# A four-layer gated block: idle products at the front, and a rearranged last layer

## The chip, the cores and the metric

The kernel runs on one core of a Trainium2 chip. The metric is the device time of one execution in microseconds (us). The engines are named as in the profile: PE is TensorE (matrix products; PEld its weight loads), DVE is VectorE, ACT is ScalarE, POOL is GpSimd, SP is SyncE.

## The reference, cut to what matters

Inputs are x of 2 x 512 tokens by 128 features and a context of 2 x 77 tokens. Four layers follow one another. Each does x = x + tanh(g) * attention(layernorm(x), context) and then x = x + tanh(g') * ffn(layernorm(x)). Everything is float32 unless a layer quantises. What is computed in the layers that the change touches:

```python
# layer 0: attention with one head over 77 keys, then an FFN of 128 -> 512 -> 128 in quantised floats
q = lin(lin(y, hW, hb), qW, qb); k, v = lin(c, kW, kb), lin(c, vW, vb)
x = x + tanh(g_xattn[0]) * lin(softmax(q k^T / sqrt(128)) v + q, oW, ob)
# layer 1: attention with 16 heads on exp(+-z) feature maps (its first scores come straight after layer 0)
# layer 3, FFN: 8-bit quantisation with one scale for the whole tensor
def quant_act(x):
    s = maximum(max(x), 1e-8) / 255
    return clip(round(x / s), 0, 255) * s, s
def quant_linear(x, w, b):     # the weights are quantised by row: scales s_w
    xq, s_in = quant_act(x)
    bq = round(b / (s_in * s_w)) * (s_in * s_w)
    return einsum('btd,fd->btf', xq, wq) + bq
h = relu(quant_linear(y, w1, b1))     # y = layernorm(x); 128 -> 512
x = x + tanh(g_ffn[3]) * quant_linear(h, w2, b2)      # 512 -> 128
```

The two max(x) run over all 1024 tokens and all features, so each is a full stop: nothing can be quantised until the last element is known.

## The kernel before, in words

The 1024 tokens are 8 tiles of 128 rows (NT), four (TPB) to each batch element b. x lives as [128 rows, 8 tiles, 128 features]. Every engine has its own program in the block, written out by hand; the only order between engines is that of counted semaphores, and each engine takes its own instructions strictly as written. A stage is mostly done twice, for b = 0 and b = 1, and engines hand over by b.

The normalisation ahead of each part is: DVE statistics of four tiles (bn_stats L1289, bn_aggr L1300), POOL's add and power for 1/sqrt(var + eps) (rstds, L381 and L382), DVE's y = (x - mean) * rstd by tile (norm_y, L1306), PE's four transposes (norm_T, L524), ACT's copy to yT (L1033).

PE's helper mm (L501) issues one product; in float32 it becomes two MATMUL instructions in the trace. keep_warm(n, spare) issues n products of the identity with itself, 128 columns each, into a bank that nobody reads: work with no result. I call them idle products below. They stand ahead of a wait, and PE can't take the instructions behind them until they are done. The kernel before has them in many places, but in none of prep0, att0 and ffn0 and at none of the first places of head_att(0) (in queries and ahead of its wait for kblk they stand for k == 1 alone), nor behind the last product of att3.

Front, in PE's order: prep0 (weights folded from pack_a, which SP's first DMA brings), norm_T(0), att0 (queries, scores, context1, transposes of the probabilities, products with v, the output projection, context2), norm_T(1), ffn0 (8 products of 512 columns with four value blocks between, then 32 products in 8-bit floats), head_att(0) (norm_T(2) for b = 0, its queries, the scores of tile 0, norm_T(2) for b = 1, its queries, and then tile by tile).

End: moe(1), 43 idle products, att3, norm_T(7), ffn3. In att3 DVE has for each b the statistics, the o3 product (L1712), the new x (L1719) and the statistics of layer norm 7; then norm_y(7, b) and a maximum over y (L1727) for both b, and gm. spread_max brings the largest of the 128 partitions to all of them in two hops: PE transposes the column gm (L975), DVE takes the maximum on one partition (L1734), PE multiplies it by a row of ones, DVE makes scale and reciprocal of it (L1736, L1737). ffn3: quantised(b) on DVE is three instructions (L1744 to L1746); five small ones give the scaled bias (semaphore sc1); PE's 4 products of 512 columns for each b; ACT's relu of each (L1242), DVE's maximum of each (L1759), spread_max(1); seven small DVE instructions (L1764 to L1770) give the scales of the last product, two of them turned into rows by PE and evicted by DVE (rowb, L1780); ACT scales and rounds 8 chunks of 128 x 512 (L1248), DVE clips each to bf16 (h3b, L1775); PE's 32 products into two banks (e3), tile by tile, each over four chunks; POOL adds the bias row to x (biased, L494); for each b DVE multiplies by the scale row and adds (two L1283), and SP stores that half of the output (L357).

## Time and profile before

| what | value |
|---|---|
| median of 3 runs | 394.62 us (393.81, 394.62, 396.89) |
| the profiled execution | 391.95 us |
| its span in the profile | 390.1 us |
| PE busy (matmul instructions) | 323.3 us, 83% |
| DVE busy | 237.9 us, 61% |
| ACT busy | 150.9 us, 39% |
| POOL busy | 158.1 us, 41% |

The profiled execution took 391.95 us, of which the span from its first to its last instruction is 390.1 us, so 1.85 us lie around it. The other runs are of executions without the profiler; they spread over 3.1 us. All positions in time below are microseconds from the start of the span. [...]

### The profile page before, as it was taken

To read this page: it belongs to the slowest core of one execution; us is meant where nothing else is said; L and a number is where in the kernel's file an instruction comes from. 1 tells how busy PE (TensorE), PEld (TensorE's weight loads), DVE (VectorE), ACT (ScalarE), POOL (GpSimd) and SP (SyncE) were. 2 spreads that over 40 slices of the span, in tenths; PEclk is the share of its full clock that TensorE was granted. 3 is DMA by queue.
4 is the path that set the end of the run, shared out by engine and by line. 5 is a ranking of instruction groups with operands and counts; after the bars stand their busy time and mean duration, and the time that the engine had idled before them with its cause. 6 is when DMAs were issued, how large, how long until landed. Compare 5 with 4: busy or idle time off the path is not lost.

```text
span 390.1 us, 7290 instructions
## 1 busy us (share of the span) xinstructions
PE 323.3 (83%) x2531; PEld 260.5 (67%) x2531; DVE 237.9 (61%) x736; ACT 150.9 (39%) x343; POOL 158.1 (41%) x183
## 2 busy tenths in 40 slices
PE   4969489997786999999999899789799989982633
PEld 3544336876685899999995477669576679961213
DVE  4573756997576155553357999764233234679876
ACT  3514227877312223232411687712054430330361
POOL 3349331333302477767314233340537752434002
PEclk9997959999998899999999999758699999997556
DMA  7990000000121777777240000000021212000001
GB/s 264 428 386 2 0 0 2 1 3 3 44 66 54 243 226 233 232 239 222 96 124 2 0 2 2 2 29 29 27 24 53 54 37 69 0 2 1 0 0 54
DMA packets 17991, 31.69 MB, mean 81 GB/s; under 512 B 2402, under 2 KB 9572, under 8 KB 17316
## 3 DMA queue, kind: packets, MB, share of 16 engines
q1 hardware_dynamic: 15524, 26.24, 19.9%
q0 software_dynamic: 2432, 4.99, 4.9%
q8 instruction: 21, 0.34, 0.4%
q14 instruction: 14, 0.11, 0.1%
HBM read 26.63 MB, written 4.59 MB: 80 GB/s over the span
## 4 chain that ended last, share of the span: by engine, by line
PE 48%; DVE 29%; issue 10%; POOL 5%; DMA 4%; ACT 4%; DVEq 0%; POOLq 0%; ACTq 0%; SPq 0%
PE bank L501 41%; DVE arena L1283 6%; DVE mx L1392 5%; PE bank L524 3%; POOL result_rows L449 2%; DVE stats L1289 2%; POOL arena L434 2%; DMA arena<-token_rows,row_from 2%; DVE y L1306 2%; PE bank L695 1%; DVE hmx L1759 1%; DVE x L1413 1%; PE bank L824 1%; ACT arena L1116 1%; DMA pack_a_sb<-pack_a 1%
## 5 line engine op out<-in xcount | busy, mean ns | idle before, releaser
L501 PE MATMUL bank<-pack_a_sb 128*128 128x128 f32 x420 | 57.0, 294 | 7.5 <-DMA pack_a_sb<-pack_a 4.2
L501 PEld LDWEIGHTS bank<-pack_a_sb 128*128 128x128 f32 x420 | 54.1, 208 | 8.2 <-DMA pack_a_sb<-pack_a 4.2
L1283 DVE TENSOR_TENSOR arena<-arena,bank 128x512 f32<-128x512 f32 (+1 forms) x38 | 23.6, 620 | 55.8 <-PE bank L501 54.9
L434 POOL DMA_INDIRECT arena<-token_rows,row_from x38 | 37.1, 977 | 40.5 <-DVE row_from L1527 29.5
L413 POOL TENSOR_TENSOR arena<-arena 128x512 f16<-128x512 f32 (+1 forms) x32 | 28.6, 916 | 60.3 <-ACT arena L1131 60.3
L449 POOL DMA_INDIRECT result_rows<-arena,row_to x38 | 37.6, 990 | 33.8 <-DVE arena L1555 28.4
L501 PE MATMUL bank<-kblk,arena 128*128 128x385 f32 (+3 forms) x112 | 40.0, 494 | 1.4 <-ACT arena L1100 0.9
L1182 ACT ACTIVATE arena<-bank 128x512 f32<-128x512 f32 (+1 forms) x38 | 20.7, 545 | 47.9 <-PE bank L501 47.9
L501 PE MATMUL bank<-d_sb,arena 128*128 (+1 forms) x274 | 37.2, 276 | 1.8 <-DVE arena L1555 1.8
L1033 ACT ACTIVATE yT<-bank 128x512 f32<-128x512 f32 x16 | 9.6, 598 | 67.8 <-PE bank L524 67.8
L501 PEld LDWEIGHTS bank<-d_sb,arena 128*128 128x128 f32 (+1 forms) x274 | 33.6, 192 | 2.7 <-issue 2.7
L1392 DVE TENSOR_REDUCE mx<-bank 128x5 f32<-128x385 f32 (+1 forms) x48 | 27.6, 575 | 8.4 <-PE bank L501 8.3
L524 PE MATMUL bank<-pack_a_sb,y 128*128 128x128 f32 x64 | 15.6, 373 | 18.3 <-DVE y L1306 16.2
L1116 ACT ACTIVATE arena<-arena 128x385 f32<-128x385 f32 (+1 forms) x48 | 26.0, 545 | 10.0 <-DVE arena L1283 8.3
L501 PEld LDWEIGHTS bank<-kblk,arena 128*128 128x128 f32 x112 | 19.8, 199 | 14.8 <-issue 9.0
L1283 DVE TENSOR_TENSOR arena<-bank,mx 128x385 f32<-128x385 f32 (+1 forms) x48 | 28.1, 585 | 1.6
L501 PE MATMUL bank<-arena,g_ring 128*128 128x128 f32 x184 | 25.3, 282 | 0.8 <-ACT arena L1176 0.7
L1126 ACT ACTIVATE arena<-bank 128x512 f16<-128x512 f32 (+1 forms) x48 | 24.9, 518 | 2.7 <-PE bank L695 2.6
L524 PEld LDWEIGHTS bank<-pack_a_sb,y 128*128 128x128 f32 x64 | 10.4, 172 | 23.3 <-issue 17.5
L1176 ACT ACTIVATE arena<-bank 128x128 f32<-128x128 f32 x38 | 10.6, 278 | 36.2 <-PE bank L824 36.2
L501 PE MATMUL bank<-arena,u_ring 128*128 128x128 f32 x184 | 24.3, 275 | 0.0
L501 PEld LDWEIGHTS bank<-arena,g_ring 128*128 128x128 f32 x184 | 23.1, 197 | 1.5 <-ACT arena L1176 1.3
(267 smaller groups left out, 602.0 us busy)
## 6 DMA issues: line engine op xcount, KB each, us to landing
g_ring<-gate SPq DMA_DIRECT2D x23, 256.0 KB
u_ring<-up SPq DMA_DIRECT2D x23, 256.0 KB
d_sb<-down SPq DMA_DIRECT2D x1, 2048.0 KB, 14.5
d_sb<-down SPq DMA_DIRECT2D x1, 1536.0 KB, 23.0
token_rows<-y SPq DMA_DIRECT2D x6, 256.0 KB, 2.2
g_sb<-gate SPq DMA_DIRECT2D x1, 1408.0 KB, 17.1
u_sb<-up SPq DMA_DIRECT2D x1, 1408.0 KB, 19.8
pack_d_sb<-pack_d SPq DMA_DIRECT2D x1, 1175.0 KB, 9.2
```

Source lines behind the costliest of these rows:

```text
L413: pool.tensor_tensor(prT[:, t % 2, 1, c0 * P:c1 * P], prF[:, c0 * P:c1 * P], prT[:, t % 2, 0, c0 * P:c1 * P], ALU.subtract)\
L434: pool.indirect_dma_start(xsl[:, s % XR, :], None, token_rows[k], row_of(row_from, s))\
L449: pool.indirect_dma_start(result_rows[k], row_of(row_to, s), ysl[:, s % YR, :], None)\
L501: return pe.matmul(o, lhsT=l, rhs=r, start=start, stop=stop, skip_group_check=True)
L524: ins = pe.transpose(ps[:, t * P:t * P + P], y[:, TPB * b + t, :], ident)
L1033: act.activation(yT[:, b, :], bank[yT_bank(l)][:, :], ACT.Copy).then_inc(sem("yT"), 1)
L1116: act.activation(pr[:, t % 2, h0 * CTX:h1 * CTX], sh[:, h0:h1, :] .rearrange("p h k -> p (h k)"), ACT.Exp, scale=scale).then_inc(sem("pr"), 1)
L1126: act.activation(prT[:, t % 2, 0, c0 * P:c1 * P], bank[2 + j][:, 0:(c1 - c0) * P], ACT.Copy)\
L1176: act.activation(xslT[:, odd, :], bank[0][:, 0:P], ACT.Copy).then_inc(sem("xslT"), 1)
L1182: act.activation(sg[:, odd, 0:F], bank[4 + 2 * odd][:, 0:F], ACT.Silu).then_inc(sem("sg"), 1)
L1283: return dve.tensor_tensor(o, a, b, op)
L1392: link(dve.tensor_reduce(mx[:, t % 2, h0:h1], s_ps, AX.X, ALU.max))
```

## The change

1. Front. 64 idle products are added on PE: 8 at the very start, on a tile of zeros that POOL now writes first of all (it is 128 x 128 now, and PE waits for it); 1 in prep0, 4 ahead of norm_T(0), 2 + 2 + 2 in att0's queries and scores, 5 behind context1, 2 ahead of the second transposes, 2 ahead of the output projection, 10 behind context2, 2 ahead of ffn0, 18 ahead of norm_T(2), 3 in queries and 3 ahead of the wait for kblk.
2. att3. The product with the row db moves from dense(b) to the place of 6 idle products ahead of q3T.
3. Maximum of the last layer norm. DVE takes the maximum of x by row and tile (xtop, 1024 elements of each partition), and from it (max x - mean) * rstd and gm. y itself is made by ACT (Identity with scale rstd and bias -mean * rstd, which DVE's negated(b) gives); POOL's norm(7, b) comes between the two q3_rstd.
4. PE at the end: 25 idle products, norm_T(7) for b = 0, 12 idle, spread_max(0), norm_T(7) for b = 1, 4 idle; 12 idle ahead of spread_max(1) and 4 behind it. 57 in all.
5. spread_max in one hop: one product of the column gm, repeated 128 times by a stride of zero, with the identity gives all 128 values on each partition; DVE takes the maximum there. The reciprocal itself releases ACT.
6. Scales. fb1 and fb2 over the weight scales, and the weight scale times tanh(g), are made long before (prep3). sc1's five instructions become three, those of the last product three, and the rows come from the same kind of product, evicted by ACT between its second and third chunk.
7. Chunks. DVE scales and rounds chunk 3 of b = 0 itself; ACT has seven. PE's last products run by chunk (3, 0, 1, 2 for b = 0), not by tile.
8. Last sum. DVE multiplies both halves by the scale row; POOL adds x for b = 0 (final0), DVE for b = 1 (final1); SP waits for these.

```diff
...
             for b in range(B):
-                sp.wait_ge(sem("x_done"), 7 * B + b + 1)
+                sp.wait_ge(sem(f"final{b}"), 1)
...
         def _(pool):
+            pool.memset(zeros[:, :], 0.0).then_inc(sem("zeros"), 1)
...
-            pool.memset(zeros[:, :], 0.0).then_inc(sem("zeros"), 1)
...
                     rstds(rsq[:, TPB * b:TPB * b + TPB], mvq[:, TPB * b:TPB * b + TPB, 1], eps6, "q3_rstd")
+                    if k == 1:
+                        norm(7, (b,))
...
                     gated_bias(6, "beta", 3)
-            norm(7)
...
                     .then_inc(sem("biased"), 1)
+            pool.wait_ge(sem("biased"), 1)
+            pool.wait_ge(sem("e3m"), 1)
+            pool.tensor_tensor(xs[8][:, 0:TPB, :], e3[:, 0:TPB, :], xb[:, 0:TPB, :], ALU.add)\
+                .then_inc(sem("final0"), 1)
...
             def mm(o, l, r, start=True, stop=True):
...
-            def keep_warm(n, spare):
+            def keep_warm(n, spare, idle=ident):
...
                 for _ in range(n):
-                    mm(bank[spare][:, 0:P], ident, ident)
+                    mm(bank[spare][:, 0:P], idle, idle)
...
             def norm_T(l, batches=range(B)):
...
             def prep0():
+                pe.wait_ge(sem("zeros"), 1)
+                keep_warm(8, 7, zeros[:, :])
...
                 mm(bank[2][:, 0:B * CTX], w("cWT"), ctxT).then_inc(sem("prep0_ps"), 1)
+                keep_warm(1, 7)
...
             def att0():
...
                 for b in range(B):
+                    keep_warm(2 - 2 * b, 7)
...
                 for b in range(B):
+                    keep_warm(2, 7)
...
                 context1()
-                for b in range(B):
+                keep_warm(5, 3)
+                for b in range(B):
+                    if b:
+                        keep_warm(2, 1)
...
                 for b in range(B):
+                    if b == 0:
+                        keep_warm(2, 1)
...
                 context2()
+                keep_warm(10, 3)
...
             def ffn0():
...
                 def queries(b):
-                    if k == 1 and b == 0:
+                    if b == 0:
...
+                if k == 0:
+                    keep_warm(18, 4)
...
                 queries(0)
-                if k == 1:
-                    keep_warm(3, 4)
+                keep_warm(3, 4)
...
                     ins.then_inc(sem("q3T_ps"), 1)
-                    keep_warm(6, 7)
+                    mm(bank[1 + b][:, :], ones[0:1, :], along(row("db")[0:1, :], TPB), stop=False)
...
                 def dense(b):
-                    mm(bank[1 + b][:, :], ones[0:1, :], along(row("db")[0:1, :], TPB), stop=False)
...
             def spread_max(n):
...
                 pe.wait_ge(sem("gm"), n + 1)
-                pe.transpose(bank[7][0:1, 0:P], gm[:, n:n + 1], ident).then_inc(sem("gmT_ps"), 1)
-                pe.wait_ge(sem("gmr"), n + 1)
-                mm(bank[7][:, P:P + 1], ones[0:1, :], gmr[0:1, n:n + 1]).then_inc(sem("gmb_ps"), 1)
+                mm(bank[7][:, 0:P], gm[:, n:n + 1].to_broadcast([P, P]), ident).then_inc(sem("gmb_ps"), 1)
...
             def ffn3():
+                keep_warm(25, 5)
+                norm_T(7, (0,))
+                keep_warm(12, 5)
                 spread_max(0)
+                norm_T(7, (1,))
+                keep_warm(4, 5)
...
                         mm(bank[1 + c][:, :], f1qT[:, c, :], yqb[:, b, :]).then_inc(sem("h3_ps"), 1)
+                keep_warm(12, 5)
                 spread_max(1)
-                for n in range(2):
-                    pe.wait_ge(sem("rowd"), n + 1)
-                    mm(bank[0][:, n * P:n * P + P], ones, rowd[:, n, :]).then_inc(sem("rowb_ps"), 1)
-                for b in range(B):
-                    for t in range(TPB):
-                        for c in range(4):
-                            pe.wait_ge(sem("h3b"), 4 * b + c + 1)
+                keep_warm(4, 2)
+                pe.wait_ge(sem("rowc"), 1)
+                for j in range(2):
+                    ins = mm(bank[0][:, j * P:j * P + P], sx[:, 9 + j:10 + j].to_broadcast([P, P]), ident)
+                ins.then_inc(sem("rowb_ps"), 1)
+                for b in range(B):
+                    for n, c in enumerate((3, 0, 1, 2) if b == 0 else range(4)):
+                        pe.wait_ge(sem("h3b"), 4 * b + n + 1)
+                        for t in range(TPB):
                             ins = mm(bank[5 + b][:, t * P:t * P + P], h3b[:, c, b, t * P:t * P + P],
-                                     f2qT[:, c, :], start=c == 0, stop=c == 3)
+                                     f2qT[:, c, :], start=n == 0 and t == 0, stop=n == 3 and t == TPB - 1)
...
             prep0()
+            keep_warm(4, 7)
...
             norm_T(1)
+            keep_warm(2, 2)
...
             att3()
-            norm_T(7)
...
                     act.activation(a3T[:, b, :], bank[3 + b][:, :], ACT.Copy).then_inc(sem("a3T"), 1)
+                for b in range(B):
+                    act.wait_ge(sem("nmr"), B + b + 1)
+                    for t in range(TPB):
+                        i = TPB * b + t
+                        act.activation(y[:, i, :], xs[7][:, i, :], ACT.Identity, bias=nmr[:, i:i + 1],
+                                       scale=rstd[:, i:i + 1]).then_inc(sem("y"), 1)
+                    norm_T(7, (b,))
...
             def ffn3():
...
                     for c in range(4):
-                        act.activation(h3[:, c, b, :], h3[:, c, b, :], ACT.Copy, bias=ROUND, scale=sx[:, 6:7])\
-                            .then_inc(sem("h3r"), 1)
+                        if b == 0 and c == 2:
+                            act.wait_ge(sem("rowb_ps"), 1)
+                            act.activation(rowb[:, :, :].rearrange("p n d -> p (n d)"), bank[0][:, 0:2 * P], ACT.Copy)\
+                                .then_inc(sem("rowb"), 1)
+                        if b == 1 or c < 3:
+                            act.activation(h3[:, c, b, :], h3[:, c, b, :], ACT.Copy, bias=ROUND, scale=sx[:, 6:7])\
+                                .then_inc(sem("h3r"), 1)
...
             att3()
-            norm_T(7)
...
                     link(dve.reciprocal(isw[:, :], sw[:, :]))
+                    tt(ratio[:, 0:4], w("fb1"), isw[:, 0:4], ALU.mult)
+                    tt(ratio[:, 4:5], w("fb2"), isw[:, 4:5], ALU.mult)
+                    link(tt(ratio[:, 5:6], sw[:, 4:5], tg[:, 7:8], ALU.mult))
...
                 a3_of(1)
+                def negated(b):
+                    dve.wait_ge(sem("ln_rstd"), 7 * B + b + 1)
+                    dve.scalar_tensor_tensor(nmr[:, tiles(b)], mv[:, tiles(b), 0], -1.0, rstd[:, tiles(b)],
+                                             ALU.mult, ALU.mult).then_inc(sem("nmr"), 1)
+
...
                     link(ins)
+                    if b:
+                        negated(0)
...
-                for b in range(B):
-                    norm_y(7, b)
-                    dve.wait_ge(sem("y"), NT * 7 + TPB * (b + 1))
-                    ins = dve.tensor_reduce(hmx[:, b:b + 1], y[:, tiles(b), :], AX.XY, ALU.max)
-                link(ins)
-                tt(gm[:, 0:1], hmx[:, 0:1], hmx[:, 1:2], ALU.max).then_inc(sem("gm"), 1)
-
-            def spread_max(n, col):
-
-                dve.wait_ge(sem("gmT_ps"), n + 1)
-                dve.tensor_reduce(gmr[0:1, n:n + 1], bank[7][0:1, 0:P], AX.X, ALU.max).then_inc(sem("gmr"), 1)
+                link(dve.tensor_reduce(xtop[:, :], xs[7][:, :, :], AX.X, ALU.max))
+                negated(1)
+                link(tt(xtop[:, :], xtop[:, :], mv[:, :, 0], ALU.subtract))
+                link(tt(xtop[:, :], xtop[:, :], rstd[:, :], ALU.mult))
+                dve.tensor_reduce(gm[:, 0:1], xtop[:, :], AX.X, ALU.max).then_inc(sem("gm"), 1)
+
+            def spread_max(n, col, done):
+
                 dve.wait_ge(sem("gmb_ps"), n + 1)
-                link(dve.tensor_scalar(sx[:, col:col + 1], bank[7][:, P:P + 1], 1e-8, 1.0 / 255.0, ALU.max, ALU.mult))
-                link(dve.reciprocal(sx[:, col + 1:col + 2], sx[:, col:col + 1]))
+                link(dve.tensor_reduce(gmr[:, n:n + 1], bank[7][:, 0:P], AX.X, ALU.max))
+                link(dve.tensor_scalar(sx[:, col:col + 1], gmr[:, n:n + 1], 1e-8, 1.0 / 255.0, ALU.max, ALU.mult))
+                dve.reciprocal(sx[:, col + 1:col + 2], sx[:, col:col + 1]).then_inc(sem(done), 1)
+                dve.wait_ge(sem(done), 1)
...
             def ffn3():
-                spread_max(0, 0)
+                spread_max(0, 0, "sy")
...
                 def quantised(b):
...
-                link(dve.tensor_scalar(sc1[:, :], sw[:, 0:4], sx[:, 0:1], None, ALU.mult))
-                link(dve.reciprocal(bint[:, :], sc1[:, :]))
-                link(tt(bint[:, :], bint[:, :], w("fb1"), ALU.mult))
-                link(dve.tensor_scalar(bint[:, :], bint[:, :], ROUND, ROUND, ALU.add, ALU.subtract))
-                tt(bint[:, :], bint[:, :], sc1[:, :], ALU.mult).then_inc(sem("sc1"), 1)
+                dve.tensor_scalar(sc1[:, :], sw[:, 0:4], sx[:, 0:1], None, ALU.mult)
+                link(dve.tensor_scalar(bint[:, :], ratio[:, 0:4], sx[:, 1:2], ROUND, ALU.mult, ALU.add))
+                dve.scalar_tensor_tensor(bint[:, :], bint[:, :], ROUND, sc1[:, :], ALU.subtract, ALU.mult)\
+                    .then_inc(sem("sc1"), 1)
...
                 dve.tensor_reduce(gm[:, 1:2], hmx[:, :], AX.X, ALU.max).then_inc(sem("gm"), 1)
-                spread_max(1, 5)
-
-                link(dve.tensor_scalar(sx[:, 7:8], sw[:, 4:5], sx[:, 5:6], None, ALU.mult))
-                link(dve.reciprocal(sx[:, 8:9], sx[:, 7:8]))
-                dve.tensor_copy(sx[:, 11:12], sx[:, 6:7]).then_inc(sem("sh3"), 1)
-                link(tt(sx[:, 8:9], sx[:, 8:9], w("fb2"), ALU.mult))
-                link(dve.tensor_scalar(sx[:, 8:9], sx[:, 8:9], ROUND, ROUND, ALU.add, ALU.subtract))
-                for n in range(2):
-                    dve.tensor_scalar(rowd[:, n, :], ident, sx[:, 7 + n:8 + n], None, ALU.mult)\
-                        .then_inc(sem("rowd"), 1)
-                for b in range(B):
-                    for c in range(4):
-                        dve.wait_ge(sem("h3r"), 4 * b + c + 1)
-                        dve.tensor_scalar(h3b[:, c, b, :], h3[:, c, b, :], ROUND, 255.0, ALU.subtract, ALU.min)\
-                            .then_inc(sem("h3b"), 1)
-                        if b == 0 and c == 0:
-                            dve.wait_ge(sem("rowb_ps"), 2)
-
-                            link(dve.tensor_scalar(rowb[:, 0, :], bank[0][:, 0:P], tg[:, 7:8], None, ALU.mult))
-                            tt(rowb[:, 1, :], bank[0][:, P:2 * P], rowb[:, 0, :], ALU.mult).then_inc(sem("rowb"), 1)
+                spread_max(1, 5, "sh3")
+                tt(sx[:, 9:10], sx[:, 5:6], ratio[:, 5:6], ALU.mult)
+                link(dve.tensor_scalar(sx[:, 8:9], ratio[:, 4:5], sx[:, 6:7], ROUND, ALU.mult, ALU.add))
+                dve.scalar_tensor_tensor(sx[:, 10:11], sx[:, 8:9], ROUND, sx[:, 9:10], ALU.subtract, ALU.mult)\
+                    .then_inc(sem("rowc"), 1)
+
+                def rounded(c, b):
+                    dve.tensor_scalar(h3b[:, c, b, :], h3[:, c, b, :], ROUND, 255.0, ALU.subtract, ALU.min)\
+                        .then_inc(sem("h3b"), 1)
+
+                link(dve.tensor_scalar(h3[:, 3, 0, :], h3[:, 3, 0, :], sx[:, 6:7], ROUND, ALU.mult, ALU.add))
+                rounded(3, 0)
+                for n in range(7):
+                    dve.wait_ge(sem("h3r"), n + 1)
+                    rounded(*((n, 0) if n < 3 else (n - 3, 1)))
+                dve.wait_ge(sem("rowb"), 1)
...
                     dve.wait_ge(sem("e3_ps"), b + 1)
-                    d = e3[:, tiles(b), :]
-                    link(tt(d, bank[5 + b][:, :].rearrange("p (t d) -> p t d", t=TPB), along(rowb[:, 0, :], TPB),
-                            ALU.mult))
-                    dve.wait_ge(sem("biased"), b + 1)
-                    tt(xs[8][:, tiles(b), :], d, xb[:, tiles(b), :], ALU.add).then_inc(sem("x_done"), 1)
+                    tt(e3[:, tiles(b), :], bank[5 + b][:, :].rearrange("p (t d) -> p t d", t=TPB),
+                       along(rowb[:, 0, :], TPB), ALU.mult).then_inc(sem("e3m"), 1)
+                dve.wait_ge(sem("e3m"), B)
+                dve.wait_ge(sem("biased"), B)
+                tt(xs[8][:, tiles(1), :], e3[:, tiles(1), :], xb[:, tiles(1), :], ALU.add).then_inc(sem("final1"), 1)
...
```

## Rows read from the trace of the kernel before

**Rows 1.** The page, part 2: granted clock in tenths, 40 equal slices.
```profile
PEclk9997959999998899999999999758699999997556
```

**Rows 2.** Stretches: from:to, length, busy of the five engines, clock, DMA, GB/s.
```profile
30.79:34.75 3.96, 3.96 (x16) 1.90 (x16) 0.69 (x1) 1.80 (x3) 3.96 (x4) 0.53 0.01 4
34.75:42.87 8.12, 8.12 (x75) 4.65 (x73) 2.95 (x5) 4.81 (x7) 4.99 (x3) 1.00 0.00 0
42.87:48.10 5.23, 0.29 (x2) 0.26 (x2) 5.06 (x23) 0.00 (x0) 1.72 (x4) 1.00 0.00 0
49.65:58.60 8.95, 8.08 (x14) 3.90 (x15) 5.09 (x9) 1.37 (x2) 2.50 (x2) 0.51 0.00 0
...
355.70:376.00 20.30, 8.10 (x22) 3.38 (x22) 17.11 (x58) 6.66 (x10) 3.66 (x6) 0.50 0.00 0
```

**Rows 3.** PE by line and form: 10 to 15, 27.5 to 34.5 and 35 to 42 us.
```profile
L501 PE MATMUL bank<-yT,wqc 128*128 128x512 f32 x4 | 3.3, 982 | 0.0
...
L501 PE MATMUL bank<-yT,pack_b_sb 128*128 128x512 f32 x4 | 3.8, 1055 | 0.0
...
L501 PE MATMUL bank<-yT,pack_b_sb 128*128 128x512 f32 x12 | 6.1, 613 | 0.0
```

**Rows 4.** Instructions in order of time (start, us): the 43 idle products before att3.
```profile
321.21 9.77 PE L501 MATMUL bank<-pack_a_sb 128*128 128x128 f32 x86
```

**Rows 5.** Instructions in order of time, att0.
```profile
19.72 0.66 PE L554 MATMUL bank<-pack_a_sb,arena 128*77 128x128 f32 x4 [0.53 <-DVE arena L1283]
...
22.08 2.10 PE L501 MATMUL bank<-pack_a_sb,arena 128*128 128x128 f32 x16
...
23.28 0.75 DVE L1334 SCALAR_TENSOR_TENSOR x<-bank,tg,xb 128x512 f32<-128x512 f32 x1 [0.31 <-PE bank L501]
```

**Rows 6.** The same view, from the layer norm after att0 to the second queries.
```profile
27.68 1.15 PE L524 MATMUL bank<-pack_a_sb,y 128*128 128x128 f32 x4 [2.80 <-DVE y L1306]
...
49.65 3.78 PE L501 MATMUL bank<-yT,bdg 128*128 128x512 f32 x4 [0.69 <-ACT yT L1033]
...
54.30 4.33 PE L501 MATMUL bank<-kblk,arena 128*128 128x462 f32 x8 [0.87 <-ACT arena L1100]
...
59.75 1.98 PE L501 MATMUL bank<-yT,bdg 128*128 128x512 f32 x4 [0.69 <-ACT yT L1033]
```

**Rows 7.** The same view, att3 and the first maximum.
```profile
336.98 1.50 ACT L1227 ACTIVATE arena<-bank,nmr,rsq 128x128 f32<-128x128 f32 x4
...
360.19 1.08 DVE L1306 TENSOR_SCALAR y<-x,mv,rstd 128x128 f32<-128x128 f32 x4
...
360.64 1.01 POOL L382 TENSOR_TENSOR rstd<-rstd,mhalf 128x4 f32<-128x4 f32 x1
...
361.30 0.69 DVE L1727 TENSOR_REDUCE hmx<-y 128x1 f32<-128x512 f32 x1
...
363.77 0.16 DVE L1283 TENSOR_TENSOR gm<-hmx 128x1 f32<-128x1 f32 x1
...
364.73 0.58 PE L501 MATMUL bank<-gmr,pack_d_sb 1*128 1x1 f32 x2 [0.37 <-DVE gmr L1734]
```

**Rows 8.** The same view, ffn3.
```profile
368.13 5.47 ACT L1242 ACTIVATE arena<-bank,bint,sc 128x512 f32<-128x512 f32 x8 [3.89 <-DVE bint L1283]
...
376.95 5.01 ACT L1248 ACTIVATE arena<-arena,sx 128x512 f32<-128x512 f32 x8 [3.36 <-DVE sx L1766]
...
379.56 2.78 POOL L494 TENSOR_TENSOR xb<-x,arena 128x512 f32<-128x512 f32 x2 [17.91 <-DVE arena L1283]
...
385.74 2.08 SPq L357 DMA_DIRECT2D out<-x  x2
386.00 0.69 DVE L1283 TENSOR_TENSOR arena<-bank,arena 128x512 f32<-128x512 f32 x1 [0.29 <-PE bank L501]
386.73 0.69 DVE L1283 TENSOR_TENSOR x<-arena,xb 128x512 f32<-128x512 f32 x1
```

**Rows 9.** One line's instructions: h3b, durations in ns min/median/max, first and last start.
```profile
L1775 DVE TENSOR_SCALAR arena<-arena x8: 411/414/1491, 377.7 to 383.6; 128x512 bf16<-128x512 f32 x8
```

More of the change, by code:

```diff
@@ L214, in build @@
         spared = sb("spared", [P, TILES1])
-        zeros = sb("zeros", [1, D])
+        zeros = sb("zeros", [P, D])
         experts = sb("experts", [1, TILES1])
@@ L267, in build @@
         gmr = sb("gmr", [P, 4])
+        ratio = sb("ratio", [P, 6])
         sx = sb("sx", [P, 12])
@@ L275, in build @@
         hmx = sb("hmx", [P, 8])
+        xtop = sb("xtop", [P, NT])
         e3 = region([P, NT, D])
-        rowd = region([P, 2, P])
         rowb = region([P, 2, P])
@@ L318, in _ @@
             for k in range(2):
-                sp.dma_start(token_rows[k][0:1, :], zeros[:, :]).then_inc(sem("zeroed"), 16)
+                sp.dma_start(token_rows[k][0:1, :], zeros[0:1, :]).then_inc(sem("zeroed"), 16)
             def tokens_out(k):
```

## The prediction

> **What bounds the kernel now.** I read the page first, then stretches of 1 to 10 us at the front and the end, where the diff is, then the chain that ended last and the instructions in order of time. The page shows the clock at nine tenths or full nearly everywhere, but low in the fourth to sixth slices and in the last four [rows 1]. The stretches sharpen it: half clock from about 28 to 34.7 us (0.53), from 48.1 to 58.6 (0.51) and from 355.7 to 386 (0.50) [rows 2]. Each fall comes after PE stood idle while DVE did a layer norm.
>
> At the front PE is itself late in these stretches: busy 3.96 of 3.96 us and 8.08 of 8.95 [rows 2]. At the end it isn't: from 355.7 to 376 DVE is busy 17.11 of 20.30 us and PE 8.10 [rows 2]. So a faster clock pays at the front, and shorter DVE work pays at the end.
>
> What half clock costs: a 512-column float32 instruction takes 3.8/4 = 0.95 us of PE in the cold stretch and 6.1/12 = 0.51 in the warm one [rows 3], a ratio of 1.86. An idle product takes 9.77/43 = 0.227 us at full clock [rows 4]; by that ratio I estimate 0.42 at half.
>
> **The start.** The clock is recorded as full in the first slice [rows 1], yet the 512-column instructions at 11 us last 982 ns, nearer to the 1055 of the cold stretch than to the 613 of the warm one [rows 3]. I take PE to be cold until about 13.5 us, and the record to lack its first state. The 8 products on zeros then take 3.4 us (8 x 0.42) and, started at about 1, end near 4.4, 0.1 to 0.2 behind the arrival of the weights.
>
> [...] By the record the 8 would cost 1.8 us and nothing would be won in att0.
>
> If they warm the clock, the two 512-column products of the queries cost 1.7 us less and the second query is some 1.5 us earlier. But 14 idle products stand between: 2 + 2 + 2 in queries and scores (1.4 us), 5 behind context1 (1.1), 2 ahead of the second transposes (0.45), 1 early in a wait. Carried through PE's queue, the second transposes come at about 19.7, where they are now [rows 5]. Then 2 more stand ahead of the output projection, which starts now at 22.08 just when the products before it end, so they cost 0.45 directly [rows 5]. I take att0 as 0.4 us later; the bounds are 1.2 earlier (all of the faster clock kept) and 2.0 later (idle products at 0.42 each).
>
> **Layer norm 1 and ffn0.** The 10 behind context2 (2.3 us) lie in PE's wait of 2.80 for y [rows 6]: nothing, and if they ran cold, 1.5 late. The 2 ahead of ffn0 delay it by 0.45. If the clock holds, the transposes give back 0.15 and the four 512-column instructions of the cold stretch 4 x 0.44 = 1.8. Net of this part: -1.5.
>
> **Layer norm 2 and the first scores.** The 18 take 4.1 us and end about 1 us ahead of the transposes that DVE's y releases: PE has almost nothing in 42.87 to 48.1 [rows 2]. Then the queries' four instructions go from 3.78 to the 1.98 that the same work takes for the second half [rows 6]: -1.8, and -0.15 in the transposes. The 3 + 3 idle lie in ACT's yT copy (a wait of 0.69 [rows 6]) and behind the queries while ACT makes the exponentials; 0 for both, at most 0.3. The scores of tile 0, 4.33 us [rows 6], become 2.3 by the ratio: -2.0. Behind them stand the transposes and second queries, now warm already, so nothing more is won. DVE and POOL follow these, and the second kblk that POOL makes is not waited for here. So -3.9.
>
> Front: 0.1 + 0.4 - 1.5 - 3.9 = -4.9 us. Nothing behind has a fixed time (weights are fetched once the routing is known), so it carries to the end. The middle I take as unchanged: three small DVE instructions in prep3 (0.5 us) lie under PE's expert products.
>
> **att3.** The product with db, 1.1 us, takes the place of 6 idle ones, 1.36; dense(b) starts 0.3 earlier, but DVE is behind it: 0. POOL's norm(7, 0), 0.2 + 1.0 us [rows 7], now stands ahead of q3_rstd(1); it has 1.2 us while DVE does the second statistics. negated(0) adds 0.16 before the second x. I take +0.1; were POOL late, 0.5.
>
> **The first maximum.** From 360.27 to 363.94 DVE does y (1.0), maximum (0.69), y, maximum, gm [rows 7]: 3.7 us. Instead: one maximum over 1024 elements, 1.25 by extension of 0.69 for 512; POOL's rstd(1) (1.0 at 360.64 [rows 7]) ends at the same time; negated(1) and three of 128 x 8 at 0.18 to 0.2 each. Together 2.1: -1.5 with the 0.1 above. y moves to ACT at 1.50 for four tiles [rows 7]; b = 0 is ready at 360.1, b = 1 with transposes and copy at 364.3, both before quantised needs them (363.6 and 365.5). PE's 25 idle end near 358.4, the 12 behind norm_T(7, 0) at 362.2, gm comes at 362.4: 0 at full clock.
>
> **Spread and scales.** A spread is now 1.4 us from gm to the value in bank 7 (its last step ends at 365.3 [rows 7]) and becomes a product (0.4) and a maximum (0.3) with two hand-overs: -0.6, twice. sc1: two instructions fewer, -0.4. ACT's relus, eight in 5.47 [rows 8], keep their pace and hide quantised(1). The 12 idle behind the h3 products start at about 368.7 and take 2.7; gm(1) comes at 372.0: hidden. Ahead of ACT's rounding three small ones go: -0.6. Its start is then 376.95 - 1.5 - 1.2 - 0.4 - 0.6 = 373.2.
>
> **Rounding and last sum.** h3b takes 414 ns, but up to 1491 while POOL makes biased (2.78 us) [rows 8, 9]. [...]
>
> From ACT's start to the last h3b is 7.1 us now (to 384.05). After: chunk 3 by DVE (0.9), rowb 1.65 after the start, two chunks held by POOL, four free: 6.2, so -0.9. PE's last product came 1.9 behind it, sixteen of b = 1 at half clock; by chunks four are left, 0.5. Then two DVE instructions ended the kernel, 1.4 us [rows 8]. Now DVE has three of 0.7 behind its last h3b: 2.2 in place of 3.4, so -1.2. POOL's final0 takes 1.4 against DVE's 1.4, so both outputs are released together, and SP issues the second 0.4 behind the first: +0.4.
>
> End: 373.2 - 376.95 = -3.7, with -0.9 - 1.2 + 0.4 = -5.4. For the end alone bounds are -3.8 (final1 held by POOL, POOL late in att3, chunk order of no use) and -6.5.
>
> **The sum.** -4.9 - 5.4 = -10.3 us: 391.95 becomes 381.6, its span 379.8. The median of the runs shown is 2.7 above the profiled execution, so I take 394.6 - 10.3 = 384.3. For a measurement, changes under about 1% can't be told from none.
>
> **Rivals.**
> (A) The clock is not won at the front, because the gaps left around ACT's and DVE's work are enough to let it fall, or rises only after the work: the 4.9 becomes 0 (idle products within the waits, 1.8 and 3.8 lost), the end stays: 394.6 - 5.4 = 389.2. For: PE was busy all through 49.65 to 58.6 with 0.9 idle and the clock came back only at 58.2 [rows 2]. Against: from 331 to 353 us, in att3, idle products with gaps of 0.7 between them go with a full clock [rows 1].
> (B) The front is won, but the end gives half: POOL's final0 and biased collide with DVE's clips and sums, and POOL is late in att3: 394.6 - 4.9 - 2.7 = 387.0. For: the 1491 ns [rows 9].
> (C) Slower. The idle products run at half clock and stand in the queue ahead of the real ones. At 0.42 each the 18 take 7.6 us and end 2.8 behind y, the 10 end 1.5 late, the small ones add 2: front +6. The 25 + 12 at the end take 15.5 from 352.9 and, with the transposes between, PE reaches the spread at 369.2 in place of 362.4, and the 12 later are 2 late: the end is -5.4 + 8.8 = +3.4. Together +9.7: 404. It decides once they run cold; below 0.3 us each most are hidden. Against: 86 such instructions held the clock at full [rows 1, 4].
> (D) The work moved does not sit on the path, at either end, and the sum is near 0: 394. Against: the busy shares of both ends [rows 2].
>
> **How the numbers follow.** My forecast 0.62, A 0.16, B 0.13, D 0.05, C 0.04. Its own range is 381 to 387.5, from the bounds of att0 (-1.6, +1.6), of the end (-1.1, +1.6) and the 1.5 by which the runs differ. The range 379.5 to 390 takes A and B in and leaves C, most of D and the tails. Faster by over 1% (under 390.7): 0.62 + 0.13 + 0.13 of A = 0.88; within 1%: 0.08; slower 0.04.
>
> **What would show it.** The clock recorded full from 24 to 60 us, the first queries of layer 1 in 2.0 us, the first scores in 2.3, scores starting 3 us earlier against x of ffn0; att0's x within 1 us of 23.3. At the end: gm 2.0 to 2.3 us behind the last statistics, spread 0.8, ACT's rounding 3.7 earlier against DVE's last x, three DVE sums in a row, output released by POOL and DVE within 0.5 us. Wrong would be: PE busy with idle products when y or gm arrives; a low clock at 50 us; DVE waiting for POOL ahead of the second x.

## The result, and the profile after

The changed kernel takes 384.56 us (median of four runs, 382.71 to 388.64) against 394.79 (four runs, 393.81 to 396.89): ratio 0.9718, 95% interval 0.9644 to 0.9793, so faster. On another chip the same kernel gave 383.88 against 392.29, ratio 0.9731, 0.9670 to 0.9792. Ratios rest on the runs within 1.5% of the fastest of their kernel, while the medians are of all runs, so that a ratio need not be the quotient of the two medians. The forecast was 384.3. The total came out as forecast; the way to it did not in two places, and the terms that the traces show add up to less than the total (see the account of the prediction).

The profiled execution of the kernel after took 388.64 us, the longest of its four; its span is 386.8. So I compare stretches, not ends, and take a second trace of the same kernel (e3, span 383.4) where it matters.

The page, part 2, answers to [rows 1]. It gives the clock that the records show as granted to PE in 40 slices, in tenths of the full one (9 is 90% or more):
```profile
PEclk9998999998996899999999999855989999999995
```
Before, the last four slices showed 7, 5, 5 and 6; now they show 9, 9, 9 and 5, the last being PE's time with little or no work. Of the low slices of the first 60 us one is left, a little (the 8). A 6 now stands in the thirteenth, behind the changed front, where 8 stood; that belongs to the middle, below. The stretches (length, busy of PE, PEld, DVE, ACT, POOL, then clock, DMA, GB/s) show which, beside [rows 2]:
```profile
30.36:33.77 3.41, 3.41 (x19) 2.12 (x19) 0.23 (x2) 1.31 (x3) 3.24 (x3) 0.51 0.00 0
33.77:47.81 14.04, 13.17 (x118) 9.24 (x114) 8.41 (x26) 5.30 (x8) 7.38 (x8) 1.00 0.01 1
49.65:58.60 8.95, 8.06 (x30) 4.63 (x31) 6.09 (x12) 3.44 (x6) 2.49 (x2) 1.00 0.00 0
351.00:379.00 28.00, 22.70 (x176) 17.96 (x174) 24.65 (x82) 14.66 (x26) 6.98 (x9) 0.99 0.00 1
```
The clock still falls in ffn0 (0.51 from 30.36 to 33.77), and stays full at layer 1's first scores and through the last layer.

The front, instructions in order of time (start, us):
```profile
0.98 3.79 PE L507 MATMUL bank<-zeros 128*128 128x128 f32 x16 [0.98 <-POOL zeros L367]
...
11.08 1.88 PE L507 MATMUL bank<-yT,wqc 128*128 128x512 f32 x4
...
21.73 0.61 PE L507 MATMUL bank<-pack_a_sb 128*128 128x128 f32 x4
...
23.27 0.75 DVE L1369 SCALAR_TENSOR_TENSOR x<-bank,tg,xb 128x512 f32<-128x512 f32 x1 [0.59 <-PE bank L507]
...
31.63 1.91 PE L507 MATMUL bank<-yT,pack_b_sb 128*128 128x512 f32 x2
...
49.50 1.98 PE L507 MATMUL bank<-yT,bdg 128*128 128x512 f32 x4
...
52.35 2.32 PE L507 MATMUL bank<-kblk,arena 128*128 128x462 f32 x8 [0.20 <-ACT arena L1124]
...
57.61 2.24 PE L507 MATMUL bank<-kblk,arena 128*128 128x462 f32 x8
```
The zeros' eight products take 3.79 us, 0.47 each, about twice the 0.227 of [rows 4]: half clock by their length, while the recorded clock is 1.00 from 0 to 5 us. The queries behind run in 1.88 us for four instructions, nearly half of the 982 ns each of [rows 3]. Yet the first x of att0 comes at 23.27, where it was at 23.28 [rows 5]; two idle products (21.73) stand in front of its output projection. x of ffn0 starts at 42.68 in both kernels. Only then does the front win: queries 3.78 to 1.98 and first scores 4.33 to 2.32, against [rows 6]. The scores of tile 1 start at 57.61; in the kernel before they stood behind the second queries, whose 1.98 us begin at 59.75, so near 61.6. That is 4.0 us.

The end in the same view, beside [rows 7, 8]:
```profile
356.52 0.16 DVE L1745 SCALAR_TENSOR_TENSOR nmr<-mv,rstd 128x4 f32<-128x4 f32 x1
356.72 1.65 ACT L1264 ACTIVATE y<-x,nmr,rstd 128x128 f32<-128x128 f32 x4 [6.34 <-DVE nmr L1745]
356.95 1.14 DVE L1764 SCALAR_TENSOR_TENSOR x<-arena,rsq,xb 128x128 f32<-128x128 f32 x4 [0.27 <-POOL rsq L384]
...
359.33 1.19 DVE L1769 TENSOR_REDUCE xtop<-x 128x8 f32<-128x1024 f32 x1
...
361.36 0.16 DVE L1773 TENSOR_REDUCE gm<-xtop 128x1 f32<-128x8 f32 x1
361.58 0.30 PEld L507 LDWEIGHTS bank<-pack_a_sb,gm 128*128 128x128 f32 x2 [0.34 <-DVE gm L1773]
...
364.81 5.46 ACT L1273 ACTIVATE arena<-bank,bint,sc 128x512 f32<-128x512 f32 x8 [1.05 <-PE bank L507]
...
372.47 1.33 ACT L1284 ACTIVATE arena<-arena,sx 128x512 f32<-128x512 f32 x2 [2.21 <-DVE sx L1780]
...
374.78 3.53 DVE L1812 TENSOR_SCALAR arena<-arena 128x512 bf16<-128x512 f32 x5 [0.30 <-ACT arena L1284]
...
379.05 1.27 POOL L500 TENSOR_TENSOR x<-arena,xb 128x512 f32<-128x512 f32 x1 [2.03 <-DVE arena L1318]
379.70 1.16 DVE L1318 TENSOR_TENSOR x<-arena,xb 128x512 f32<-128x512 f32 x1
380.34 0.93 SPq L358 DMA_DIRECT2D out<-x  x2
```
From the second x of att3 (356.95) to the end of the last DVE sum (380.86) it is 23.9 us; before, from 357.81 (the second L1719, 2.38 ahead of the y at 360.19 in [rows 7]) to 387.42 [rows 8], 29.6. So 5.7 us are gone from the work. But the span does not end with it. Its last part in the waits of SP (engine and line, waited for: total, times, longest), after and then before:
```profile
SPq L74 <- PEq L74: 3.0, 1, 3.0
```
```profile
SPq L74 <- PEq L74: 0.2, 1, 0.2
```
In the trace after, SP's wait for the DMA of the output (2.3 us in the same view) is over at its branch at 383.6, the DMA share is 0.00 from 383.5 to 384 us, and SP waits 3.0 us more. In each of the fourteen traces line 74 has one instruction DRAIN of each of the five engines, and the last of the five ends 0.2 to 0.3 us ahead of the end of the span. Three of them in the kernel after (ns min/median/max, first and last start):
```profile
L74 PEldq DRAIN  x1: 623/623/623, 378.4 to 378.4; - x1
L74 POOLq DRAIN  x1: 7592/7592/7592, 379.0 to 379.0; - x1
...
L74 SPq DRAIN  x1: 7/7/7, 383.8 to 383.8; - x1
```
They end at 379.0 (PE), 386.6 (POOL) and 383.8 (SP), the other two at 377.3 (ACT) and 380.9 (DVE). So SP's wait, which the view puts down to PE, ran on for 7.8 us behind PE's drain and ended 0.2 behind POOL's. POOL's last instruction, final0, ended at 380.32: its drain ends 6.3 us behind. Before, POOL's last was the bias:
```profile
L74 POOLq DRAIN  x1: 9115/9115/9115, 379.5 to 379.5; - x1
```
It ended at 379.56 + 2.78 = 382.34 [rows 8], the drain at 388.6, again 6.3, and SP ended the kernel at 389.9. So the drain was always there, hidden by 1.3 us. From the last DVE sum to the end of the span it is now 5.94 us and was 2.68: of 5.7 us won, 3.3 are given back.

### The profile page after: what moved, and what is told of

Read it like the earlier page. It is cut to its first block, busy times and chain, and to the rows that moved or that the text cites. A ratio compares the mean times of both kernels' runs of the same rounds, so it can differ in the third digit from the quotient of the medians.

```text
span 386.8 us, 7724 instructions
## 1 busy us (share of the span) xinstructions
PE 338.8 (88%) x2747; PEld 282.4 (73%) x2747; DVE 234.3 (61%) x726; ACT 153.7 (40%) x351; POOL 158.9 (41%) x184
## 4 chain that ended last, share of the span: by engine, by line
PE 48%; DVE 27%; issue 10%; POOL 6%; ACT 4%; DMA 3%; ACTq 0%; SPq 0%; DVEq 0%; POOLq 0%
PE bank L507 43%; DVE arena L1318 6%; DVE mx L1427 5%; POOL result_rows L451 2%; PE bank L530 2%; DVE stats L1324 2%; POOL arena L436 2%; DMA arena<-token_rows,row_from 2%; POOL rstd L384 1%; PE bank L712 1%; DVE hmx L1802 1%; DVE y L1341 1%; DMA arena<-result_rows 1%; DVE x L1448 1%; PE bank L842 1%
## 5 line engine op out<-in xcount | busy, mean ns | idle before, releaser
L507 PE MATMUL bank<-pack_a_sb 128*128 128x128 f32 x622 | 83.5, 291 | 3.3 <-issue 1.8
L507 PEld LDWEIGHTS bank<-pack_a_sb 128*128 128x128 f32 x622 | 80.1, 207 | 5.3 <-issue 5.3
L507 PE MATMUL bank<-kblk,arena 128*128 128x385 f32 (+3 forms) x112 | 38.0, 473 | 0.7 <-ACT arena L1124 0.2
L507 PEld LDWEIGHTS bank<-kblk,arena 128*128 128x128 f32 x112 | 18.8, 189 | 12.2 <-issue 6.4
L383 POOL TENSOR_TENSOR rstd<-mv,eps 128x4 f32<-128x4 f32 x16 | 3.2, 203 | 53.6 <-DVE mv L1335 53.6
L507 PE MATMUL bank<-arena,u_ring 128*128 128x128 f32 x184 | 25.2, 281 | 0.0
L507 PEld LDWEIGHTS bank<-arena,u_ring 128*128 128x128 f32 x184 | 23.2, 198 | 0.0
```

Source lines behind the costliest of these rows:

```text
L507: return pe.matmul(o, lhsT=l, rhs=r, start=start, stop=stop, skip_group_check=True)
```

## The experiments

Ratios are to the kernel before on the same chip, with their 95% interval. "Tail" is the time from the end of the last DVE sum to the end of the span. "Middle" is the time from DVE's first maximum of tile 1 in layer 1 to the second x of att3; of the change it holds only prep3's small instructions and att3, where the traces before and after differ by 0.2 us when the clock is full. Kernels e1, e2, e4 and e5 ran on one chip, e3, e8, e9 and e10 on a second, e6, e7 and e11 on a third; e12 ran by itself, again beside the kernel before.

**e1, the front alone.** The 64 idle products put into the kernel before.

> The kernel before with the front's 64 idle products alone. Theory: the clock stays full at the first queries and scores of layer 1 and scores of tile 1 start near 57.6 us in place of 61.6, so the time falls by about 4 us (ratio 0.990). Rival 1: what the front wins is lost again in the middle, as in the trace after, where the first x of layer 2's expert part came only 1.0 earlier: ratio 0.997 or more. Rival 2: the idle products cost as much as they win: scores of tile 1 not earlier than 61, ratio 1.00.

387.37 us against 392.83, ratio 0.9847 (0.9797 to 0.9898). In its trace the second half of x arrives 0.8 us later than in the traces before and after, and att0 ends 1.25 later; the scores of tile 1 start at 58.53 all the same, and the span is 4.2 shorter (385.9). The forecast of 4 us lies at the edge of the interval; by the medians it is 5.5, and I can't place the 1.5 more. Rivals 1 and 2 fall: in this trace the middle takes 294.1 us, 295.3 before, so the loss in the middle of the trace after is not due to the front (below).

**e2, the end alone.**

> The kernel after without the front's 64 idle products: only the end is changed. Theory: from the second x of layer norm 7 to the last sum the end is 5.5 us shorter, ratio 0.985 to 0.987, and with e1 the two add up to that of the whole change (0.972). Rival: the parts don't add: end alone gives 0.980 or lower, and the front nearly nothing.

390.93 us against 392.83 (12 and 17 runs), ratio 0.9945 (0.9914 to 0.9976). From the second x (358.58) to the last sum (382.48) 23.9 us, as in the kernel after; tail 6.0. So the size was wrong in the theory as stated, and for a reason that the rival didn't have: I had not yet read the drain. 5.7 less 3.3 is 2.4 us, and 1.9 were measured. The front and the end add to 0.979; the whole change gave 0.972 and 0.973. The intervals overlap, and I leave these 2 us open.

**e3, the kernel after again, and e8, the last sum of b = 0 back on DVE.**
```diff
-            pool.wait_ge(sem("biased"), 1)
-            pool.wait_ge(sem("e3m"), 1)
-            pool.tensor_tensor(xs[8][:, 0:TPB, :], e3[:, 0:TPB, :], xb[:, 0:TPB, :], ALU.add)\
-                .then_inc(sem("final0"), 1)
...
-                dve.wait_ge(sem("e3m"), B)
-                dve.wait_ge(sem("biased"), B)
-                tt(xs[8][:, tiles(1), :], e3[:, tiles(1), :], xb[:, tiles(1), :], ALU.add).then_inc(sem("final1"), 1)
+                    dve.wait_ge(sem("e3m"), b + 1)
+                    dve.wait_ge(sem("biased"), b + 1)
+                    tt(xs[8][:, tiles(b), :], e3[:, tiles(b), :], xb[:, tiles(b), :], ALU.add)\
+                        .then_inc(sem(f"final{b}"), 1)
```

> The kernel after itself, on the chip of the next three. Theory: POOL's final drain ends 6.3 us behind its last instruction (seen in six traces), so the last DVE sum and the end of the span stand 5.9 to 6.0 us apart, where 2.7 stood in the kernel before; ratio to before 0.968 to 0.978. Rival: the tail of 3 us was chance, and a new trace shows 2.7 to 3.1.

> The kernel after with the last sum of b = 0 back on DVE, in the order multiply, add, multiply, add; POOL's last instruction is again the bias for b = 1. Theory: DVE's end comes 0.2 to 0.5 us later than in the kernel after (one sum more, but nothing held by POOL), POOL's drain ends before the output has landed, and the tail falls from 5.95 to 2.7: 2.7 to 3.1 us shorter in all, ratio 0.992 to 0.993 against the kernel after. Rival: the tail belongs to something else in the new end (its semaphores, PE's products by chunk) and stays 5.9; then the time rises by 0.3.

e3: 383.88 us, tail 5.9. e8: 379.98 us (six runs each, before 392.29), ratio 0.9665 (0.9607 to 0.9723), tail 2.7. Its last instructions and the close:
```profile
368.90 2.80 POOL L496 TENSOR_TENSOR xb<-x,arena 128x512 f32<-128x512 f32 x2 [13.44 <-ACT arena L1277]
...
374.96 0.69 DVE L1314 TENSOR_TENSOR x<-arena,xb 128x512 f32<-128x512 f32 x1
```
```profile
L74 POOLq DRAIN  x1: 9133/9133/9133, 368.9 to 368.9; - x1
...
L74 SPq DRAIN  x1: 7/7/7, 378.2 to 378.2; - x1
```
The drain ends at 378.0, 6.3 behind POOL's last at 371.70, and SP at 378.2: they are level now. DVE does all four sums and is only 0.1 us later than with POOL's help (24.0 us from the second x). The final DVE sum takes 0.69, and 1.16 in the kernel after and 0.95 in e3, where POOL ran beside it: in both it ends 0.54 to 0.55 behind POOL's sum, while the multiplication beside that same sum, which has one input in PE's bank, takes 0.7 as it does in e8. In all eight traces with POOL's last sum the final DVE sum takes 0.86 to 1.32 and ends 0.54 to 0.55 behind POOL's; by what means, no run shows. POOL's share of the last step therefore won 0.1 us and cost 3.2 in the tail. The tail sorts all fourteen traces: 5.94 to 6.02 us in the eight with POOL's last sum, 2.68 to 2.77 in the five without it, and 6.8 in e10, next.

**e10, a tiny late instruction on POOL.** The kernel before, with one memset of a row behind the last sum.
```diff
+            pool.wait_ge(sem("x_done"), 8 * B)
+            pool.memset(zeros[:, :], 0.0).then_inc(sem("zeros"), 1)
```

> The kernel before with one tiny instruction on POOL (a memset of one row) behind DVE's last sum, which nothing needs. Theory: POOL's drain takes 6.3 us from its last instruction whatever this is, so the span ends 6.2 to 6.5 us behind DVE's last sum in place of 2.7: 3.6 to 3.9 us longer, ratio 1.009 to 1.010. Rival: the drain is long only behind the 128 x 512 sums; then the span ends with the output and the time is the same.

397.70 us against 392.29, ratio 1.0123 (1.0069 to 1.0177).
```profile
390.54 0.19 POOL L497 MEMSET zeros<- 1x128 f32 x1 [5.12 <-DVE x L1285]
```
```profile
L74 POOLq DRAIN  x1: 6508/6508/6508, 390.5 to 390.5; - x1
```
The memset ends at 390.73 and the drain at 397.0: 6.3 us again, and a tail of 6.8. For the two instructions seen, a sum of 128 x 512 and a memset of one row, the size makes no difference. The theory holds; the price is 4.1 us by the tail and 5.4 by the medians, over the forecast 3.9. The rest of the 5.4 is open. (This trace's span of 397.3 can't be set against 390.1: the second half of x arrives 2.4 us later in it.)

**e4, a bridge (idle products between the two halves) in layer norm 1, and e9, the bridge with e8's end.**
```diff
-                keep_warm(10, 3)
+                keep_warm(11, 3)
...
-            norm_T(1)
-            keep_warm(2, 2)
+            norm_T(1, (0,))
+            keep_warm(3, 2)
+            norm_T(1, (1,))
```

> The kernel after, with 3 idle products between the two halves of norm_T(1) in place of the 2 ahead of ffn0, and 11 in place of 10 behind context2. Theory: in the trace after the clock fell at 30.4 us because PE's work between 27.1 and 30.5 was thin; with the gap at 28.7 filled it stays full, ffn0's first products take 0.85 in place of 1.7 us and x of ffn0 comes 1.5 to 2.2 us earlier than 41.95 (ratio to the kernel after 0.995). Rival: the clock falls all the same, since the gap of 0.3 to 0.7 us at 29.7 and the wait for y stay; x of ffn0 comes 0.4 earlier at most (the 2 idle products that no longer stand ahead of it).

> e4 and e8 together: the 3 idle products between the halves of norm_T(1), and the last sums on DVE. Theory: the two are at different ends and add, 1.9 and 2.9 us: 4.8 us under the kernel after, ratio to before 0.958 to 0.963. Rival: the middle takes back what the front wins, so only the 2.9 of the end stays: 0.965 or more.

In e4's trace the clock is full from 28 to 34 us, and x of ffn0 starts at 40.82, 1.9 earlier:
```profile
28.00:34.00 6.00, 5.68 (x40) 3.21 (x39) 2.84 (x8) 3.10 (x6) 5.25 (x6) 1.00 0.07 26
340.00:344.00 4.00, 3.31 (x14) 2.90 (x15) 1.71 (x7) 0.60 (x1) 0.00 (x0) 0.59 0.02 4
```
But the clock fell in att3 instead (0.59 above), 1.0 us was lost there, and the time is that of the kernel after: 383.63, ratio 0.9744 (0.9688 to 0.9800). Such a fall in att3, with 0.6 to 1.0 us lost, stands in five of the eleven traces with the new att3 (e4, e6, e7, e9, e12; from 338 to 354 us the clock is 0.70 in e7 and 0.89 in the others) and in none of the three with the old one (before, e1, e10). The new one has the product with db in place of 6 idle products; whether that is the reason no run tests. e9 gave 382.06, 0.9711 (0.9658 to 0.9764), no better than e8. e8's own trace has no bridge and yet no fall in ffn0:
```profile
30.36:33.77 3.41, 3.41 (x23) 2.00 (x23) 1.02 (x3) 2.09 (x4) 3.14 (x3) 1.00 0.00 0
```
Its x of ffn0 starts at 41.27, 17.9 us behind that of att0 where it is 19.1 to 19.6 in the traces in which the clock fell. PE's instructions up to there are those of the kernel after, which lost the clock in both of its traces. Without the bridge, the two traces with e8's end (e8, e12) keep the clock in ffn0 (1.00 from 30 to 34 us) and the seven others with the 10 idle products behind att0 lose it (0.57 to 0.65). One trace to a kernel can't tell whether that is chance or goes with the changed program, so part of e8's time may be this and not the tail. The bridge does its local work, and its worth for the whole time is not shown.

**e5, the new end without its 57 idle products.**

> The kernel after without the 57 idle products of its last layer. Theory: the end's gain is made by fewer and moved DVE instructions, and PE at half clock adds only some 0.1 to 0.2 us at each of the two spreads, at the rows and at the last four products of a chunk: the time is 0.3 to 1.0 us longer than with them (ratio to the kernel before 0.973 to 0.976). Rival: the full clock carries the end: 2.5 us longer or more (0.979 and over). Second rival: the idle products only get in the way and the time is shorter without them (under 0.970).

385.66 us against 392.83, ratio 0.9812 (0.9760 to 0.9865). The clock is half from 366 to 376 us and 0.62 in the mean from 352 to 366, and from the second x to the last sum it is 25.1 us in place of 23.9. At the first spread DVE waits 0.89 us for PE:
```profile
356.09 0.29 DVE L1773 TENSOR_REDUCE gmr<-bank 128x1 f32<-128x128 f32 x1 [0.89 <-PE bank L507]
```
So the idle products are worth 1.2 us here, and the rest of the 5.7, 4.5, comes with the rearranged work: fewer DVE instructions, y on ACT, PE's order by chunk. Only the spread of these was taken back by itself (e11). That lies between my 0.3 to 1.0 and the rival's 2.5: each of the two spreads waits 0.3 longer, and the other 0.6 is spread over the rest of the chain.

**e6, without the 24 idle products ahead of layer 1.**

> The kernel after without the 18 + 3 + 3 idle products ahead of layer 1's first scores; the other 40 of the front stay. Theory: the clock falls to half near 46 to 49 us, the first queries take 3.8 us again and the first scores 4.3, and from x of ffn0 to the scores of tile 1 it is 19.9 us as in the kernel before, where 15.9 stands in the kernel after: 4 us longer, ratio to before 0.982 to 0.986. Rival: the idle products of att0 and of the layer norm behind it have done the work and the clock stays full without these: within 1 us of the kernel after.

388.45 us against 391.63, ratio 0.9829 (0.9750 to 0.9909).
```profile
47.80:58.00 10.20, 8.62 (x16) 4.34 (x17) 5.95 (x13) 1.97 (x3) 4.26 (x4) 0.50 0.00 0
```
```profile
49.67 3.78 PE L507 MATMUL bank<-yT,bdg 128*128 128x512 f32 x4 [0.69 <-ACT yT L1056]
54.32 4.09 PE L507 MATMUL bank<-kblk,arena 128*128 128x462 f32 x8 [0.87 <-ACT arena L1123]
```
The clock is half, queries and scores are back at 3.78 and 4.09, and from x of ffn0 to DVE's first maximum of tile 1 it is 19.6 us (before 19.9, after 15.9). So 3.7 of the 4.0 us hang on these 24 products. (In this trace the clock also fell in att3.)

**e7, without the 28 idle products of prep0 and att0, and e12, the same with e8's end.**

> The kernel after without the idle products of prep0 and att0 (8 on zeros, 1, 4, 2, 2 + 2, 5, 2, 2: 28); the 10, 2, 18, 3, 3 behind stay. Theory: what the early full clock wins in att0 the idle products in its queue cost again, so from the first statistics to the first x of att0 it is 18.1 us with or without them, and the time is the same within 0.5%; the clock rises near 14 us as in the kernel before. Rival 1: they help: that stretch is 1 us or more longer without them. Rival 2: they cost: it is 0.5 to 1 us shorter without them.

> e8 (last sums on DVE) and e7 (no idle products in prep0 and att0) together. Theory: the 28 idle products at the start are worth nothing, so this is e8 within 0.5%: ratio to before 0.963 to 0.971, from the first statistics to the first x of att0 17.8 to 18.1 us, from the last DVE sum to the end of the span 2.7. Rival: in e8 the early full clock carried on through ffn0, and without it the clock falls at 27 to 30 us, so this is 1.8 us longer than e8: 0.971 or more.

e7: median 386.18 us against 391.63, ratio 0.9736 (0.9658 to 0.9815), as for the kernel after, but from two of its four runs. From the first statistics to the first x of att0 17.9 us; with the 28, and in the kernel before, 18.1. Its trace also shows idle products in the way: the clock was half ahead of the last layer norm (0.50 from 345 to 350 us), the 25 idle products ran late, and DVE waited 1.43 us at the first spread where it waits 0.58 in the kernel after:
```profile
361.86 0.29 DVE L1767 TENSOR_REDUCE gmr<-bank 128x1 f32<-128x128 f32 x1 [1.43 <-PE bank L507]
```
From the second x to the last sum it takes 24.7 us in place of 23.9. e12: median 385.03 against 393.72, ratio 0.9663 (0.9584 to 0.9741) beside e8's 0.9665, from two of its six runs. Its tail is 2.8, the stretch to att0's x is 18.5, over the 17.8 to 18.1 expected, and its rival falls, since the clock is full in ffn0. By the medians of all runs e7 and e12 are each near 1% longer than the kernel that still has the 28. So the stretch in which the 28 products stand is no shorter with them, to 0.4 us; for the whole time neither a gain of 1% nor none is shown.

**e11, the two-hop spread back in the new end.**

> The kernel after with the two-hop spread of before (transpose, maximum on one partition, product with a row of ones); all else of the end stays. Theory: each spread is 0.5 to 0.6 us longer, measured from gm to the reciprocal's end, 1.0 to 1.2 us in all at the last DVE sum. Rival: with a full clock a hop is so short (0.3 us) that two of them are no slower than one with a maximum over 128 partitions.

384.79 us against 391.63, ratio 0.9817 (0.9762 to 0.9871). The trace tells more than the time. Kernel e11, the second maximum:
```profile
364.01 0.16 DVE L1807 TENSOR_REDUCE gm<-hmx 128x1 f32<-128x8 f32 x1
...
365.48 0.16 DVE L1783 RECIPROCAL sx<-sx 128x1 f32<-128x1 f32 x1
```
From gm's start to the reciprocal's end 1.63 us, with one hop 1.42 (371.02 to 372.44), in the kernel before about 1.93. So a hop saves 0.2; the other 0.3 lies between the kernel before, with a clock of 0.50 from 362 to 378 us, and e11, with 1.00 from 363 to 366. The second hop costs 0.2 a spread where the theory had 0.5 to 0.6, so the rival is nearer; the whole stretch to the last sum is 24.3 us in place of 23.9.

## Why the prediction was right or wrong, point by point

**The start and att0.** Right that PE starts at half clock, by the lengths, and that the record lacks it (1.00 from 0 to 5 us): 0.47 us for a product on zeros, and four query instructions in 3.32 us before, 1.88 after. I took att0 as 0.4 later and the start as 0.1; measured 0. In e7 the stretch is 0.2 shorter without the 28 products, in e12 0.4 longer, so gain and queue cancel about.

**Layer norm 1 and ffn0, -1.5.** The step "if the clock holds" failed in six traces of the seven with this front (after, e1, e3, e5, e6 and e11; not in e8). Where it fell, ffn0 won nothing to 0.3. The 10 idle products ended at 27.1 and the clock fell at 30.36, with thin work between. Where it held, the gain was the forecast one: 1.5 in e8, and 1.8 in e4, which has no idle products ahead of ffn0.

**Layer norm 2 and the first scores, -3.9.** Measured -4.0 in the trace, and e6 takes 3.7 of it away. The terms fit: queries 1.80, scores 2.0.

**Middle, 0.** Not shown either way. The middle takes 295.3 us in the trace before, 298.4 in that of the kernel after, 295.5 in e3 and 294.1 in e1; over all fourteen traces it runs from 291.3 to 298.4. That spread is as large as the front or the end. The clock falls between 240 and 280 us in the three traces read there, at other moments each time:
```profile
240.00:280.00 40.00, 32.12 (x292) 28.62 (x289) 21.51 (x81) 12.95 (x30) 11.07 (x14) 0.74 0.06 18
```
(the kernel after; 0.75 in the kernel before, 0.70 in e8). What sets the moment is open.

**The end to the last DVE sum.** Forecast -5.8 (the -5.4 with the 0.4 of the second output taken out), measured -5.7 (357.81 to 387.42 before, 356.95 to 380.86 after). By steps: ACT's rounding starts 15.52 us behind the second x, before 19.14: -3.6 for -3.7. In that, the maximum -1.5 for -1.5; the spreads -0.5 each for -0.6; the small scale work the rest. From ACT's start to the last h3b 5.8 for 6.2, from there to the last sum 2.6 for 2.2, since final1 took 1.16 beside POOL, 0.5 more than the 0.69 alone. The bound of -3.8 counts with final1 held by POOL; what it takes for that was my estimate, which no run shows, and the eight traces with POOL's last sum show 0.2 to 0.6 more than alone. The sizes hold; that PE's order by chunk gave its share was not tested by itself.

**Output, +0.4.** Here the account of the end failed. SP's own part came as forecast: it was done 2.5 us behind the last sum before and 2.9 after. But I put POOL's drain at nothing, though the trace of before held it: a drain of 9.1 us that ended 1.3 us ahead of SP's. The tail grew by 3.3, not 0.4. Who moves the last instruction of an engine moves its drain too.

**Why the total still fits.** By luck in good part. The terms that the traces show are 0 in att0, 0 in ffn0 (1.5 where the clock holds), -4.0, and -5.7 with +3.3 at the end: 6.4 to 7.9 us gained where I had 10.3. e1 and e2 together measured 7.4 by their medians (5.5 and 1.9); the whole measured 10.2 and 8.4 on two chips. So 0.5 to 3.8 us of the measured gain have no place in the account, and they happen to fill what ffn0 and the drain took. Single executions differ by as much: the middle alone by 7 us. Rival B had the right neighbourhood, half of the end's gain lost to POOL, but by collisions; the collision was 0.5 us, the drain 3.3. Rival A came true for ffn0 in those six traces (its 1.8) and fell for the first scores (its 3.8). Rival C fell as a whole, since the clock is full at most of the idle products (1.00 from 33.77 to 47.81 us, 0.99 from 351 to 379) and they are hidden; e7's first spread, 0.85 late, is a small case of it.

**A better version.** e8, the change with both last sums on DVE: 0.9665 of the kernel before; its median is 3.9 us (1.0%) under that of the kernel after on the same chip, and the tail explains 3.2. The two intervals overlap; it is the tails and e10 that carry the cause.

## What to carry to other kernels

Read the closing instructions of every engine before moving work to another one at the end: POOL's drain, 6.3 us behind its last instruction in these traces, hid under the output as long as POOL was done early and set the end when it was not, and a busy share doesn't show it. Idle products paid where PE was late right behind a wait (3.7 of 4.0 us from 24 products) and shortened nothing where they stood in the queue that is itself the path (28 products, within 0.4 us). Where a chain of small steps on DVE was the path, rearranging it gave 4.5 us with the clock mostly at half. And before a total that agrees is believed, add up the terms as measured: here they gave 6.4 to 7.9 of 10.3.

## What the runs showed of the hardware

POOL's final drain ended 6.25 to 6.35 us behind its last instruction in all fourteen traces, after sums of 128 x 512 (thirteen) and after a memset of one row (e10). In the kernel after PE's had ended at 379.0, 0.1 behind its last product, and DVE's at 380.9, level with its last sum. The granted clock is recorded as 1.00 from 0 to 5 us in every trace, though in the kernel after the first products run at half speed: 0.47 us for an idle product on zeros, 0.227 for one at full clock. With the same instructions on PE up to there, the clock fell in ffn0 in two executions (0.57 from 30 to 34 us in after, 0.65 in e3) and not in a third (1.00 in e8), whose program differs in the last layer alone.
